# A decoder block with a routed expert layer: residual carried in the gathered rows, more gather buffers, another order at the start and end of the expert stage

### What is the reference?

```python
x = x + attn(layernorm(x))
x = x + xattn(layernorm(x), ctx)
t = layernorm(x)
logits = silu(t @ rw1 + rb1) @ rw2 + rb2
w = softmax(top-2 of logits, -inf elsewhere)
eo_e = silu(t @ ew1_e + eb1_e) @ ew2_e + eb2_e      # for each expert e
x = x + (t + sum_e w_e * eo_e)
```

### Which lines change?

- A row of `rows` grows from 264 to 520 words: behind the normed row and the gates it carries (x + t) / 2. `base` is now a part of `rows`. ScalarE halves x1 in place, in each group, after the first softmax of cross attention; the third layer norm gets a quarter of the epsilon.
- Weighing an output adds the gathered half residual: both of a token's pairs bring half. The load of `resid` and the four sums with it are gone.
- There are 11 gather buffers instead of 3, and 6 output slots instead of 3. A gather waits for the tile that used its buffer to have been weighed. A scatter trails its gather by 10 tiles instead of 8.
- First layers of tiles 1 to 3 stand ahead of the second half of the last group's rows on TensorE, and the steps of the last group's router are moved by one.
- The last group's x + t is made earlier in the stage, and its store has to land before the gathers of tile 17 and later.
- The last block is loaded, summed and stored in two halves; the stores of blocks 1 and 2 wait until the last load has been asked for.

```diff
--- before.py
+++ after.py
@@ -69,15 +69,16 @@
...
 SLOTS = 3
+GOT, YS = 11, 6
 STEPS = 6
...
 TILES = (B * L * 2 + E * (P - 1)) // P
-TRAIL = 2 * LAG + 2
+TRAIL = 10
 GATES = 8
...
 OLD = B - GB
-CHOOSE, NEW_COUNTS, NEW_LANES = 3, 6, 8
+CHOOSE, NEW_COUNTS, NEW_LANES = 4, 7, 9
 FULL = -(-(OLD * L * 2 - E * (P - 1)) // P)
@@ -107,9 +108,8 @@
...
     eb1, eb2, pick_expert = (a[k] for k in ("eb1", "eb2", "pick_expert"))
-    rows = nc.dram_tensor("rows", [B * L, ROW // 2], U32, kind="Internal").ap()
+    rows = nc.dram_tensor("rows", [B * L, RW + D], U32, kind="Internal").ap()
     picked = nc.dram_tensor("picked", [2 * B * L, D], F32, kind="Internal").ap()
-    base = nc.dram_tensor("resid", [B * L, D], F32, kind="Internal").ap()
     split = nc.dram_tensor("split", [P, PARTS, MC, 2, D], F16, kind="Internal").ap()
@@ -267,8 +267,9 @@
...
         c_t = ctxt
-        rows_t = rows.rearrange("(g b p) w -> g p b w", b=GB, g=G)
-        base_t = base.rearrange("(g b p) d -> g p b d", b=GB, g=G)
+        whole_rows = rows.rearrange("(g b p) w -> g p b w", b=GB, g=G)
+        rows_t = [whole_rows[g, :, :, 0:RW] for g in range(G)]
+        base_t = [whole_rows[g, :, :, RW:RW + D] for g in range(G)]
 
@@ -300,16 +301,18 @@
...
 
-        room = Room(cst)
-        got = [room.cells(RW, U32) for _ in range(SLOTS)]
+        homes = [Room(cst)] + [Room(t[:].rearrange("p a b c -> p (a b c)")) for t in (p2, pn2, pT2)]
+        homes += [Room(v2[:].rearrange("p b n -> p (b n)"))] * (GOT - len(homes))
+        got = [room.cells(RW + D, U32) for room in homes]
         room = Room(up_f[:, E // 2:E].rearrange("p e n -> p (e n)"))
...
         room = Room(wch[:].rearrange("p h d -> p (h d)").bitcast(F32))
-        ys = [room.cells(D) for _ in range(SLOTS)]
-        resid = v2[:].rearrange("p b n -> p (b n)").rearrange("p (b d) -> p b d", b=B)
+        ys = [room.cells(D) for _ in range(4)]
+        room = Room(wcl[:].rearrange("p h d -> p (h d)").bitcast(F32))
+        ys += [room.cells(D) for _ in range(YS - 4)]
         z0 = up_f[:, 0:E // 2].rearrange("p e n -> p (e n)").rearrange("p (b d) -> p b d", b=B)
@@ -335,7 +338,7 @@
...
         early_done, out_done = sem("early_done"), sem("out_done")
-        summed, fin_done, resid_in = sem("summed"), sem("fin_done"), sem("resid_in")
+        fin_done, last_z1_in, last_z1_asked = sem("fin_done"), sem("last_z1_in"), sem("last_z1_asked")
 
@@ -403,7 +406,7 @@
...
                 sp.wait_ge(base_done, r + 1)
-                sp.dma_start(base_t[r], x2[:]).then_inc(base_out, 16)
+                sp.dma_start(base_t[r], x2[:].bitcast(U32)).then_inc(base_out, 16)
                 keep_part(4 * r + 1)
@@ -436,10 +439,8 @@
...
             sp.wait_ge(base_done, G + 1)
-            sp.dma_start(base_t[G - 1], x2[:]).then_inc(base_out, 16)
+            sp.dma_start(base_t[G - 1], x2[:].bitcast(U32)).then_inc(base_out, 16)
             sp.wait_ge(base_out, 16 * G + 16)
-            sp.dma_start(resid.rearrange("p (g b) d -> p g b d", b=GB),
-                         base.rearrange("(g p b) d -> p g b d", b=GB, g=G)).then_inc(resid_in, 16)
             sp.wait_ge(early_done, 1)
@@ -456,8 +457,12 @@
...
                 sp.wait_ge(fin_done, g + 1)
+                if g == 1:
+                    sp.wait_ge(last_z1_asked, 1)
                 sp.dma_start(out_t[g], z0[:, g * GB:(g + 1) * GB]).then_inc(out_done, 16)
-            sp.wait_ge(out_done, 16 * G)
+            sp.wait_ge(fin_done, G)
+            sp.dma_start(out_t[G - 1][:, HALVES[0]], z0[:, (G - 1) * GB:][:, HALVES[0]]).then_inc(out_done, 16)
+            sp.wait_ge(out_done, 16 * (G + 1))
 
@@ -523,10 +528,11 @@
...
                 if t >= SLOTS:
-                    pool.wait_ge(tp_free, t - SLOTS + 1)
-                    pool.wait_ge(gated, t - SLOTS + 1)
+                    pool.wait_ge(gathered[s], 16 * (t // SLOTS))
+                if t >= GOT:
+                    pool.wait_ge(y_free, t - GOT + 2)
                 known = B if t >= FULL else OLD
-                pool.indirect_dma_start(got[s], None, rows[0:known * L],
+                pool.indirect_dma_start(got[t % GOT], None, rows[0:known * L],
                                         bass.IndirectOffsetOnAxis(src_row[:, t:t + 1], 0),
@@ -536,29 +542,36 @@
...
                     pool.wait_ge(dst_done, 2)
+                if t >= SLOTS:
+                    pool.wait_ge(scattered[s], 16 * (t // SLOTS))
                 pool.wait_ge(y_free, t + 2)
-                pool.indirect_dma_start(picked, bass.IndirectOffsetOnAxis(dst_row[:, t:t + 1], 0), ys[s], None,
+                pool.indirect_dma_start(picked, bass.IndirectOffsetOnAxis(dst_row[:, t:t + 1], 0), ys[t % YS], None,
                                         bounds_check=2 * B * L - 1, oob_is_err=False).then_inc(scattered[s], 16)
...
             pool.wait_ge(row_out, 16 * (G - 1) + 16)
+            pool.wait_ge(base_out, 16 * (G - 1) + 16)
             pool.wait_ge(idx_done, 1)
             gather(0)
+            pool.wait_ge(pj_full[0], PJ * (G - 1) + PROJ + 4)
+            pool.wait_ge(pj_full[1], PJ * (G - 1) + PROJ + 4)
             gather(1)
...
             gather(4)
+            gather(5)
             power(3, G, HALVES[1])
-            for t in range(SLOTS + 2, TILES):
+            for t in range(6, TILES):
                 if t == FULL:
                     pool.wait_ge(row_out, 16 * G + 16)
+                    pool.wait_ge(base_out, 16 * G + 16)
                     pool.wait_ge(idx_done, 2)
                 gather(t)
+                if t == TRAIL:
+                    pool.wait_ge(gdiff, G)
+                    pool.tensor_tensor(ge[:], euler[:], gd[:], ALU.pow).then_inc(gexp, 1)
                 if t >= TRAIL:
                     scatter(t - TRAIL)
-                if t == CHOOSE + 5:
-                    pool.wait_ge(gdiff, G)
-                    pool.tensor_tensor(ge[:], euler[:], gd[:], ALU.pow).then_inc(gexp, 1)
                 if t == NEW_LANES + 5:
@@ -739,6 +752,9 @@
...
                     last.then_inc(sc_free[s], 1)
+                    if n == 0:
+                        act.wait_ge(x1_bias, 2 * g + 1)
+                        copy(x1[:], x1[:], 0.5).then_inc(x1_bias, 1)
 
@@ -808,22 +824,23 @@
...
                     silu(t - 1)
-                if t == 0:
-                    last_high(1)
+                if t == 2:
+                    last_turned(1)
+                if t == 3:
+                    last_hidden(1)
                 if t + 2 < TILES:
                     take(t + 2)
-                if t == 0:
+                if t == 1:
                     last_hidden(0)
-                if t == 1:
-                    last_turned(1)
-                if t == 2:
-                    last_hidden(1)
+                    last_high(1)
             act.wait_ge(base_out, 16 * G + 16)
...
                 act.wait_ge(scattered[s], 16 * (TILES // SLOTS))
-            act.dma_start(z1[:, (G - 1) * GB:], picked_t[1, G - 1]).then_inc(z1_in[G - 1], 16)
-            act.wait_ge(fin_done, G)
-            act.dma_start(out_t[G - 1], z0[:, (G - 1) * GB:]).then_inc(out_done, 16)
+            for bs, landed in zip(HALVES, (z1_in[G - 1], last_z1_in)):
+                act.dma_start(z1[:, (G - 1) * GB:][:, bs], picked_t[1, G - 1][:, bs]).then_inc(landed, 16)
+            act.sem_inc(last_z1_asked, 1)
+            act.wait_ge(fin_done, G + 1)
+            act.dma_start(out_t[G - 1][:, HALVES[1]], z0[:, (G - 1) * GB:][:, HALVES[1]]).then_inc(out_done, 16)
 
@@ -838,7 +855,7 @@
...
                 dve.wait_ge(ln[k]["stats"], 2 * n + 2)
-                dve.tensor_scalar(veps[:, bs], mv[:, bs, 1], EPS, None, ALU.add).then_inc(ln[k]["var"], 1)
+                dve.tensor_scalar(veps[:, bs], mv[:, bs, 1], EPS if k < 3 else 0.25 * EPS, None, ALU.add).then_inc(ln[k]["var"], 1)
 
@@ -904,7 +921,7 @@
...
                 dve.wait_ge(ln[3]["xn"], G + h)
-                dve.scalar_tensor_tensor(out=x2[:, bs], in0=xn[:, bs], scalar=1.0 / UP, in1=x2[:, bs], op0=ALU.mult,
+                dve.scalar_tensor_tensor(out=x2[:, bs], in0=xn[:, bs], scalar=0.5 / UP, in1=x2[:, bs], op0=ALU.mult,
                                          op1=ALU.add).then_inc(base_done, 1)
@@ -931,7 +948,7 @@
...
                 dve.wait_ge(ln[3]["xn"], r + 1)
-                dve.scalar_tensor_tensor(out=x2[:], in0=xn[:], scalar=1.0 / UP, in1=x2[:], op0=ALU.mult,
+                dve.scalar_tensor_tensor(out=x2[:], in0=xn[:], scalar=0.5 / UP, in1=x2[:], op0=ALU.mult,
                                          op1=ALU.add).then_inc(base_done, 1)
@@ -1318,18 +1335,18 @@
...
                     dve.wait_ge(y_free, t - GATES + 2)
-                dve.tensor_scalar(gate[t % GATES][:], got[s].bitcast(F32)[:, bass.ds(e + D, 1)], MID_DOWN, None,
+                dve.tensor_scalar(gate[t % GATES][:], got[t % GOT].bitcast(F32)[:, bass.ds(e + D, 1)], MID_DOWN, None,
                                   ALU.mult).then_inc(gated, 1)
...
             def weigh_out(t):
```

(95 more changed lines are left out.)

### Where does the old version spend its time?

The page is one execution under the profiler, slowest core; times in us unless marked ns, Lnnn a source line. Parts: engine busy times, 40 slices in busy tenths (PEclk is TensorE's granted clock), DMA queues, the critical chain, the costliest instruction groups (busy, mean ns, idle before and its releaser), DMA issues.

```text
span 469.9 us, 12265 instructions
## 1 busy us (share of the span) xinstructions
PE 439.1 (93%) x4204; PEld 300.8 (64%) x4204; DVE 344.7 (73%) x864; ACT 277.7 (59%) x719; POOL 162.4 (35%) x168
## 2 busy tenths in 40 slices
PE   7999999999999999999999999798899999999960
PEld 3454478665468856547866545686776787888840
DVE  5956668786856887776779688998578875555486
ACT  4664676265556726656635764663765787887730
POOL 1210332130034040023204003233456877777550
PEclk9999999999999999999999999999999999999995
DMA  7921000416210033440041521646123247223655
GB/s 291 364 94 47 1 1 3 136 45 225 89 46 0 9 125 115 152 137 2 1 134 48 179 87 54 256 177 231 42 81 101 82 139 271 74 92 84 200 202 224
DMA packets 20722, 54.52 MB, mean 116 GB/s; under 512 B 3541, under 2 KB 10206, under 8 KB 19904
## 3 DMA queue, kind: packets, MB, share of 16 engines
q1 hardware_dynamic: 16640, 43.34, 26.3%
q0 software_dynamic: 3744, 9.47, 6.8%
q10 hardware_dynamic: 288, 1.05, 0.6%
HBM read 37.00 MB, written 17.76 MB: 117 GB/s over the span
## 4 chain that ended last, share of the span: by engine, by line
PE 73%; DVE 12%; issue 5%; ACT 2%; POOL 1%; DMA 1%; DVEq 1%; ACTq 0%; POOLq 0%
PE pj L1565 14%; PE pair L1565 12%; PE op L1860 8%; PE tpA L1968 3%; PE pair L1968 3%; PE pj L1958 3%; PE pair L1958 2%; PE op L1958 2%; PE sc L1958 2%; PE pj L1832 2%; PE sc L1795 2%; PE sc L1565 2%; PE sc L1755 2%; PE pair L1970 2%; PE tpA L1970 2%
## 5 line engine op out<-in xcount | busy, mean ns | idle before, releaser
L738 ACT ACTIVATE p<-sc,nm 128x128 f32<-128x128 f32 (+1 forms) x128 | 41.8, 341 | 36.4 <-DVE nm L1386 36.1
L1565 PE MATMUL pj<-up,up_f 128*128 128x512 f16 x240 | 58.4, 380 | 2.1 <-DVE rope L1006 1.3
L1565 PE MATMUL pair<-up,up_f 128*128 128x512 f16 x240 | 58.3, 379 | 0.8 <-DVE down L1390 0.8
L529 POOL DMA_INDIRECT cst<-rows,src_row x39 | 47.4, 1215 | 26.9 <-issue 7.5
L540 POOL DMA_INDIRECT picked<-wch,dst_row x39 | 40.4, 1035 | 24.4 <-issue 8.9
L1565 PEld LDWEIGHTS pj<-up,up_f 128*128 128x128 f16 x240 | 22.5, 98 | 30.1 <-DVE rope L1006 2.9
L1565 PEld LDWEIGHTS pair<-up,up_f 128*128 128x128 f16 x240 | 23.2, 98 | 28.7 <-DVE rope L1006 1.5
L1860 PE MATMUL op<-wch,outs 128*128 128x256 f16 x240 | 40.3, 273 | 0.0
L471 POOL TENSOR_TENSOR rstd<-veps,nhalf 128x4 f32<-128x4 f32 (+1 forms) x14 | 13.1, 933 | 74.4 <-DVE veps L841 73.9
L572 ACT ACTIVATE up_f<-sc 128x512 f16<-128x512 f16 x39 | 23.2, 595 | 16.6 <-PE sc L1755 16.4
L1860 PE MATMUL op<-wcl,outs 128*128 128x256 f16 x120 | 32.7, 273 | 0.0
(11 more groups left out here) (299 smaller groups left out, 1115.1 us busy)
## 6 DMA issues: line engine op xcount, KB each, us to landing
raws<-in_staged SPq DMA_DIRECT2D x12, 512.0 KB, 5.4
split<-halved SPq DMA_DIRECT2D x12, 512.0 KB, 3.8
down<-split SPq DMA_DIRECT2D x4, 1024.0 KB
rows<-row SPq DMA_DIRECT2D x4, 528.0 KB, 3.3
up<-in_ctx SPq DMA_DIRECT2D x4, 512.0 KB, 5.0
v<-in_w SPq DMA_DIRECT2D x2, 1024.0 KB, 8.9
resid<-outs SPq DMA_DIRECT2D x4, 512.0 KB, 2.9
up<-split SPq DMA_DIRECT2D x1, 2048.0 KB, 9.7
```

What stands on the lines that cost most here:

```text
L529: pool.indirect_dma_start(got[s], None, rows[0:known * L], bass.IndirectOffsetOnAxis(src_row[:, t:t + 1], 0), bounds_check=known * L - 1, ...
L738: last = act.activation((p2[:, 0], p2h)[s][:, i, :], logit(s)[:, i, :], ACT.Exp, bias=nm2[:, s, i:i + 1], scale=1.0, accum_out=sum2[:, s, ...
L1565: last = pe.matmul(out, w(c), v(c), start=(i == 0), stop=(i == len(terms) - 1))
```

### How fast was the old version?

| what | before |
|---|---|
| median time | 472.24 us |
| profiled execution: time | 471.75 us |
| its span | 469.9 us |
| TensorE (PE) busy | 439.1 us, 93% |
| VectorE (DVE) busy | 344.7 us, 73% |
| ScalarE (ACT) busy | 277.7 us, 59% |
| GpSimd (POOL) busy | 162.4 us, 35% |
| mean granted TensorE clock | 0.988 |
| 39 gathers (issue on GpSimd) | 47.4 us, 1215 ns each |
| 39 scatters (issue on GpSimd) | 40.4 us, 1035 ns each |
| TensorE in the chain that ended last | 73% |

### What happened to the run time?

New time over old: 1.0034, so close to no change.

The change made the kernel slower: 474.38 us (median of 21 runs, 471.31 to 477.38) against 472.29 us (median of 21 runs, 471.36 to 475.26) for the kernel before, timed beside it. The ratio is 1.0034, with a 95% interval of 1.0021 to 1.0047. The profiled execution took 474.29 us, with a span of 471.9 us against 469.9.

A forecast was written before the change was run, and what follows sets the result against it. The prediction took TensorE to bound the expert stage, with gains only at its two ends: 472.24 - 4 (start and smaller waits) - 4 (tail) = 464.2, stated as 464.5 us, range 461.5 to 468.5 us.

The forecast's parts named there:

- about 2 more from smaller waits: TensorE up to 370 us, busy 19.48 of 20 us: about 2 us won from smaller waits.
- the strongest way to slower: Between 345 and 372 us, early residual halves and doubled gather bytes delay tiles: 10 us lost against 8 gained, 474 us.
- the hole: Start of the expert stage: TensorE's 2.28 us wait for the last group's turned rows; 2 us expected back.
- the mechanism: Tail: no residual sums, three other sums before the last load lands, six output slots, half sums and store; 4 us won.
- an earlier last store: Tail: two half sums of 0.6 us end near 462.6, 2.9 us sooner than before.
- a last store of half the size: End of the tail: half a store lands perhaps 1 us sooner.
- The last load is asked for near 458.9: Tail: the last load's request, at 459.59 before, comes near 458.9, as six output slots end the weighing about 0.7 us sooner.
- a half I estimate at 2.5: Tail: half of the last load takes an estimated 2.5 us, where a whole one takes 3.4 us.
- The middle of the stage: Expert stage, TensorE busy throughout 410 to 430 us: work per tile stays, so nothing counted.
- ScalarE's halving: ScalarE's halving of x1 falls into its waits for the softmax maxima: nothing counted.
- The doubled bytes: Gathered rows of twice the bytes: nothing counted for the long middle; named only within the 10 us risk between 345 and 372 us.

### Why was the prediction wrong?

I forecast 464.5 us: 4 us won at the start of the expert stage and up to 370 us, 4 us in the tail, nothing lost. The kernel took 474.38 us, 2.1 us more than the kernel before. In the profiled executions the last tile's first layer was to start 4 us sooner and started 3.1 us later, and the way from there to the end was to be 4 us shorter and was 1.1 us shorter.

**The main cause: the residual of the last group is made too early.** Since the gathered rows carry the residual, the last group's x + t must be in DRAM before the gathers of tile 17 and later. Therefore its two halves, 0.68 us of VectorE each, moved into the stretch in which VectorE also does the last group's router work and sets TensorE's pace. With this move alone, the kernel before took 475.44 us instead of 472.18, 3.3 us more, of which the trace shows 2.2 us by tile 14. In the other direction, the changed kernel with the old order took 472.49 us with the early halves and 469.83 us with late ones (and rows without the residual). That is 2.7 us less, or 1.9 to 2.2 us when each is measured against the kernel before that ran beside it; in the traces the last tile started 2.68 us sooner.

The step that failed is the sum's term for the stretch up to 370 us: "about 2 more from smaller waits", with nothing for the earlier halves. They stood in the forecast only as the strongest way to slower, at a price of 10 us for them and the doubled gather bytes together, and that way ended at 474 us. That the kernel took 474.38 us is luck: the halves cost about 2 to 2.7 us and not 10, and the 8 us that were to be won beside it did not come. VectorE was busy for only 16.6 of 20 us from 350 to 370 us before the change, but its work sits in a chain: a second layer on TensorE waits for VectorE's low half of the hidden values, and that stands behind whatever VectorE has to do first. With an early half ahead of it, that wait was 0.93 us with the old order and 1.46 us in the changed kernel, where the kernel before had 0.17 at the same second layer. How much of the 1.46 us the half makes, and how much the moved router steps beside it, was not measured.

A half costs more than its 0.68 us, about 1 us. With the old order there was a gap of 1.3 us ahead of VectorE's next gate behind each half, where 0.7 us stood before the change behind the first and 0.34 us behind the second, and the trace names nothing that it waited for. What makes that gap stays open. In the kernel before with the early halves, 0.9 of the 3.1 us at the last tile came another way, by a gather that was late while the stores and loads of the residual filled the DMA engines.

**The start: the hole did not close.** The forecast counted 2 us back of a hole of 2.28 us on TensorE, by putting other work around it. I asked what stands on TensorE's queue and not when its data come. The turn of tile 3 now stands ahead of the router's first matmuls, and its gather, issued at 322.1 us, was usable only at 331.8 us, since two weight loads of 1 MB each shared the DMA engines with it (300 to 392 GB/s from 327 to 331 us). TensorE stood for 2.77 us, against 2.28 before. With these loads held back until that gather had landed, the kernel took 471.42 us and the wait vanished, but 2.02 us of waiting for the weights took its place: the DMA engines, already moving 388 to 416 GB/s from 329 to 335 us, could not bring both in time. With the old order put back the kernel took 472.49 us, 1.9 us less than the changed one, so the new order is a loss where it was counted as a gain. It is one through this collision, as far as the runs tell: with the loads held back the new order is 1.1 us faster than the old one by the medians, though the intervals of the two ratios overlap a little. The old order with the loads held back was not tried.

**The clock.** After the hole TensorE's granted clock was 0.57 from 332.5 to 334 us and 0.50 from 334 to 336 us, that is 1.2 GHz, and a first layer took 2.51 instead of 1.50 us. I had nothing for that in the sum. In another run with the same order the wait was 2.02 us, the clock stayed at 1.00, and the last tile started 1.9 us sooner. The Trainium skill says in "TensorE: Matmul & The Clock Gate", section "What's actually happening", that the array's clock is set by how busy the engine has been recently. The traces agree in so far as each fall told here came behind a wait of TensorE. With the new order the time ran from 471.3 to 477.4 us, with the old one from 471.5 to 472.7 us. But the clock can fall with the old order, too: in its variant with the late halves it was 0.50 from 330 to 332 us, and yet tile 4 started at 340.93 us, against 341.06 to 341.52 us in the three traces of that order in which it held. So with the old order the fall costs nothing that shows, while with the new one it reached the last tile.

**The tail: the mechanism was right, its size was not.** I expected 4 us there and the trace shows 0.8 us: from the last weighed output to the end it is 12.7 us against 13.5, and 12.2 us in the best variant, the one with the old order and late halves. The four residual sums are gone, but they had hidden DMA time. Of the 4 us, 2.9 were to come from an earlier last store: it leaves 9.2 us after the last weighed output, against 9.1 before, so nothing came. The other 1 us, for a last store of half the size, did come: from that store to the end it is 3.5 us against 4.4. The step that was mis-sized is "The last load is asked for near 458.9", with "a half I estimate at 2.5". The load was asked for at 463.96 us. The start slipped by 2.8 us; beyond that the last scatter took 3.96 us from its issue to the load behind it, against 2.45 before, with the load of block 2 and the store of the first block, which VectorE had kept back before, beside it. With that store held back it was 2.88 us, so the store made 1.1 us of the difference; the share of the load was not measured. And the sums could start 2.8 us (first half) and 3.7 us (second half) after the loads were asked for. With the first store held back the last stores also landed so much later that the tail ended as late (12.9 us): from 465 to 468 us the DMA engines were full at 412 GB/s, as they were in the kernel before at 407 GB/s. That the stores of two engines do not add up fits the Trainium skill, "Trainium Kernel Development and Optimization", section "Key Constraints": DMAs issued from different queues all run on the same 16 DMA engines. The trace agrees, with the last two stores, one from each of two engines, taking 4.6 and 4.3 us when the others are held back into them, against 3.4 and 3.1.

**What was right.** The middle of the stage did not change (tiles 14 to 38 take 71.4 us before and after). ScalarE's halving cost nothing that shows: the first tile starts at 323.7 to 324.5 us in the six kernels that have it and at 324.2 and 324.3 us in the two that do not. The doubled bytes were no main cost: with narrow gathers the kernel took 473.18 us, 1.2 us less and not clear of the noise, with the wait at the start still 2.59 us and the last tile at the same place.

The ledger, from the profiled executions: at the last tile, +2.68 us for the early halves, +1.25 for the new order (1.9 by the medians) and -0.82 for all the rest make +3.11 us; the path from there to the last weighed output gives 0.31 us back and the tail 0.80: +2.0 us of span. Another 0.6 us of the time lie outside the span, in every kernel that has the rest of the change; no run shows why. The +2.68 holds what narrower rows may be worth beside the late halves; with the new order narrower rows alone moved the last tile by 0.01 us. The new order together with late halves was not tried, so the ledger takes the two costs to add up. The -0.82 is all that the rest of the change won by the last tile, where 4 us were forecast for the start and the smaller waits.

### What carries over to other kernels?

Before data are made to ride along with other data, look at when they must then be ready: the deadline may push work into the one stretch in which its engine sets the pace. Here 1.4 us of VectorE's work cost about 2 to 2.7 us in that way, while the sums that it saved in the tail had been hiding DMA time. A risk that is named belongs into the sum, with a price of its own. When an order of instructions is changed to fill a hole, ask for each piece when its data land, with the transfers beside it, and not only when its turn comes. In this tail, which moves a few MB, removing compute or shifting stores won little, since the DMA engines were full near its end.

### What did the runs show of the hardware that I had not expected?

- A wait of 2.77 us on TensorE was followed by about 3 us at 1.2 GHz, and a wait of 2.02 us at nearly the same place, in another run, by none. In a third run a wait of 2.02 us ahead of the first second layer was followed by 0.50 of the clock. And a wait of 2.28 us at one place was followed by 0.50 in one trace and by no fall in three. The length of the wait alone does not tell.
- An indirect gather of 128 rows of 2080 bytes took 9.7 us from its issue to its first use beside two loads of 1 MB (322.1 to 331.8 us); with 1056 bytes a row it was hardly faster there (a wait of 2.59 us instead of 2.77). Without the two loads beside it the wait was gone.
- VectorE's gap ahead of the step that begins with a register load was 0.34 us in most tiles and 1.0 to 1.3 us in those with an early half, in two kernels, and 1.25 us behind the second half in the changed kernel, each without a named releaser. Behind the same half made later, with the router's steps done, it was 0.34 to 0.35 us.
